# Projections, row products and buffer homes in another order in a four-layer graph kernel

### Which function is being tuned?

```python
x = layernorm(x + L0(x, adj))            # normalised, gated adjacency times x
# L1: three GCN layers, then an output projection
h = relu(adj @ (x @ W0 + b0)); h = relu(adj @ (h @ W1 + b1)); h = relu(adj @ (h @ W2 + b2))
x = layernorm(x + (h @ Wout + bout) * nodemask)
# L2: the transposed adjacency
support = x @ weight
x = layernorm(x + einsum('bmn,bmo->bno', adj, support) + bias)
x = layernorm(x + L3(x, adj))            # adj @ x, weight, batch norm over all graphs
```

### Which lines change?

In the third GCN layer the first two blocks are projected after step 3 instead of step 8 of block 2's aggregate. Row products 0 to 3 move from behind step 3 of block 3's aggregate to behind step 13 of block 2's. Product 4 now stands inside block 3's aggregate, and product 5 where product 4 stood, ahead of the last projection. The homes of loads 8 to 15 are dealt in another turn, with what each load waits for; the next graph's first loads wait for 14 products of the graph before instead of 11 (`OPEN_L2` only offsets the counter `l2_used`).

```diff
--- before.py
+++ after.py
@@ -261,9 +261,9 @@
         col_flat = col_ring[:, :, :, :].rearrange("p q t c -> p (q t c)")
         L2_SLOTS = tuple((buf[:, 0:HC2], buf[:, HC2:N]) for buf in (row_flat, col_flat, k_slot[:, 0, :], k_slot[:, 1, :]))\
             + ((xs32, y[:, :]), (ht[:, 0:HC2], ht[:, HC2:N]))
-        L2_HOME = (0, 1, 4, 2, 0, 1, 4, 2, 3, 5, 0, 2, 3, 5, 2, 3)
+        L2_HOME = (0, 1, 4, 2, 0, 1, 4, 2, 0, 3, 5, 1, 2, 0, 3, 5)
         L2_TURN = tuple(L2_HOME[:i].count(h) for i, h in enumerate(L2_HOME))
-        L2_BEFORE = {4: 0, 5: 1, 6: 2, 7: 3, 10: 4, 11: 7, 12: 8, 13: 9, 14: 11, 15: 12}
+        L2_BEFORE = {4: 0, 5: 1, 6: 2, 7: 3, 8: 4, 11: 5, 12: 7, 13: 8, 14: 9, 15: 10}
 
         PRODS = KP
 
@@ -297,7 +297,7 @@
 
         OPEN = 1
         OPEN_K = 2
-        OPEN_L2 = 7
+        OPEN_L2 = RING
 
         def start_at_one(eng, *opened):
             for s in opened:
@@ -358,7 +358,7 @@
             sp.dma_start(w0row, w0[C - 1, :].partition_broadcast(P)).then_inc(consts_in, 16)
             with sp.Fori(0, B) as b:
 
-                sp.wait_ge(l2_used, b * T - 5 + OPEN_L2)
+                sp.wait_ge(l2_used, b * T - 2 + OPEN_L2)
                 sp.wait_ge(y_out, (b + 1) * 16)
                 sp.dma_start(x0[:, :], x_in[bass.ds(b, 1), :, :].rearrange("a p n -> p (a n)")).then_inc(x_in_done, 16)
                 for q in range(Q):
@@ -381,9 +381,9 @@
                         sp.wait_ge(y_out, (b + 2) * 16)
                     elif i == 3:
                         sp.wait_ge(agg, aggs(b, 1, Q))
-                    elif i == 8:
+                    elif i == 9:
                         sp.wait_ge(agg, aggs(b, 2, Q))
-                    elif i == 9:
+                    elif i == 10:
                         sp.wait_ge(proj, b * 2 * EPI + 4 + OPEN)
                     else:
                         sp.wait_ge(l2_used, b * T + L2_BEFORE[i] + 1 + OPEN_L2)
@@ -666,24 +666,25 @@
                 aggregate(b, 1, 3)
                 messages(b, 2, 2)
                 first_aggregates(b, 2, [[lambda: messages(b, 2, 3)], []])
-                aggregate_part(b, 2, 2, 0, HALF)
+                aggregate_part(b, 2, 2, 0, 3)
                 pe.wait_ge(msg_f, (b + 1) * 2 * Q)
                 for c in range(2):
                     pe.wait_ge(relu, (b * LAYERS + 2) * Q + c + 1)
                     project(1, wouts[:, :], c)
-                aggregate_part(b, 2, 2, HALF, T)
-
-                aggregate_part(b, 2, 3, 0, 4)
+                aggregate_part(b, 2, 2, 3, 14)
                 pe.wait_ge(e_x, b * 2 * EPI + 2 + 1)
                 for i in range(4):
                     row_product(b, i)
+                aggregate_part(b, 2, 2, 14, T)
+                aggregate_part(b, 2, 3, 0, 4)
                 pe.wait_ge(relu, (b * LAYERS + 2) * Q + 3)
                 project(1, wouts[:, :], 2)
+                row_product(b, 4)
                 aggregate_part(b, 2, 3, 4, T)
-                row_product(b, 4)
+                row_product(b, 5)
                 pe.wait_ge(relu, (b * LAYERS + 2) * Q + 4)
                 project(1, wouts[:, :], 3)
-                for i in range(5, T):
+                for i in range(6, T):
                     if i == HALF:
                         pe.wait_ge(e_x, b * 2 * EPI + 2 + 2)
                     row_product(b, i)
```

### What did one profiled run look like?

How to read it: one execution, slowest core, us unless ns; L and a number is a source line. 1 busy time by engine, 2 the same in 40 slices (tenths; PEclk the granted TensorE clock), 3 DMA queues, 4 the chain that set the end, 5 groups by cost and what they waited for, 6 DMA issues and landing times.

```text
span 2445.0 us, 41563 instructions
## 1 busy us (share of the span) xinstructions
PE 2148.4 (88%) x12690; PEld 998.7 (41%) x12788; DVE 1298.6 (53%) x2629; ACT 947.7 (39%) x1959; POOL 609.0 (25%) x596
## 2 busy tenths in 40 slices
PE   4889899998999989998999989999899989999800
PEld 2344344443445434453445434454344534454300
DVE  7940288314972179511982149721795119821179
ACT  5830177103751058311771037510583117710111
POOL 2510044101540034200441014400342004410055
PEclk9999999999999999999999999999999999999955
DMA  8920788028951489117880289414891178802431
GB/s 237 322 82 18 258 275 277 27 74 278 302 173 44 163 280 312 55 43 271 275 263 27 86 276 303 163 44 174 268 307 61 43 265 278 266 27 79 154 146 69
DMA packets 338026, 431.58 MB, mean 177 GB/s; under 512 B 17267, under 2 KB 280437, under 8 KB 323445
## 3 DMA queue, kind: packets, MB, share of 16 engines
q1 hardware_dynamic: 335200, 420.31, 51.9%
q10 hardware_dynamic: 2708, 9.44, 1.2%
HBM read 417.11 MB, written 12.58 MB: 176 GB/s over the span
## 4 chain that ended last, share of the span: by engine, by line
PE 73%; DVE 9%; DMA 8%; issue 5%; ACT 2%; POOL 1%; SPq 0%; ACTq 0%; DVEq 0%; POOLq 0%
PE acc L525 14%; PE side L417 9%; PE acc L480 9%; PE acc L482 9%; PE acc L481 9%; PE acc L428 8%; PE acc L543 7%; DMA pair<-adj 4%; DMA col_ring<-adj 3%; PE side L420 2%; PE side L470 2%; DVE at L941 1%; PE side L450 1%; PE side L435 1%; ACT gate L727 1%
## 5 line engine op out<-in xcount | busy, mean ns | idle before, releaser
L1340 POOL TENSOR_TENSOR pair<-pair,gate 128x512 f32<-128x512 f32 x256 | 326.2, 1274 | 650.4 <-DVE pair L940 622.6
L525 PE MATMUL acc<-at,xs 128*64 128x512 f16 x3072 | 396.6, 399 | 41.9 <-DVE xs L1049 34.7
L417 PE MATMUL side<-ident,col_ring 128*128 128x128 f32 x2048 | 338.9, 289 | 89.5 <-DVE at L941 39.5
L480 PE MATMUL acc<-at,pair 128*128 128x512 f16 (+1 forms) x1024 | 388.3, 379 | 0.0
L481 PE MATMUL acc<-at,pair 128*128 128x512 f16 (+1 forms) x1024 | 388.1, 379 | 0.0
L482 PE MATMUL acc<-at,pair 128*128 128x512 f16 (+1 forms) x1024 | 388.1, 379 | 0.0
L724 ACT ACTIVATE at<-side 128x512 f32 (+1 forms) x512 | 306.0, 598 | 195.3 <-PE side L417 168.0
L417 PEld LDWEIGHTS side<-ident,col_ring 128*128 128x128 f32 x2048 | 218.1, 142 | 378.5 <-issue 196.0
L941 DVE TENSOR_TENSOR at<-side,at 128x512 f32 (+1 forms) x512 | 349.4, 682 | 0.0
L727 ACT ACTIVATE gate<-side 128x512 f32<-128x512 f32 x512 | 305.0, 596 | 0.1
L428 PE MATMUL acc<-pair,v 128*64 128x512 f32 x1024 | 273.5, 618 | 12.3 <-POOL v L1353 6.2
(11 more groups left out here) (156 smaller groups left out, 2068.8 us busy)
## 6 DMA issues: line engine op xcount, KB each, us to landing
col_ring<-adj SPq DMA_DIRECT2D x512, 256.0 KB, 5.0
row_ring<-adj SPq DMA_DIRECT2D x128, 512.0 KB, 5.6
ht<-adj SPq DMA_DIRECT2D x128, 512.0 KB, 5.6
pair<-adj SPq DMA_DIRECT2D x56, 1024.0 KB, 6.6
row_ring<-adj SPq DMA_DIRECT2D x24, 1024.0 KB, 6.1
col_ring<-adj SPq DMA_DIRECT2D x16, 1024.0 KB, 6.8
ht<-adj SPq DMA_DIRECT2D x16, 1024.0 KB, 6.1
xs<-adj SPq DMA_DIRECT2D x16, 512.0 KB, 4.9
```

Of the source, the lines that this page charges most:

```text
L417: mm = nc.tensor.transpose(turn[:, q % 2, t * P:(t + 1) * P], col_ring[:, q, t, :], ident[:, :])
L480: nc.tensor.matmul(out_c, hi, at_q(0, j, c), start=start, stop=False)
L525: mm = nc.tensor.matmul(acc[g * C:(g + 1) * C, home, :], xs[:, i, part_ * C:(part_ + 1) * C], at[:, h, i, c:c + W], start=(first and n == ...
L1340: nc.gpsimd.tensor_tensor(k, k, gate[:, 0, :], ALU.mult).then_inc(k_done[q], 1)
```

### How fast was the old version?

| what | value |
|---|---|
| time, median of 3 runs | 2447.7 us (2446.26 to 2449.11) |
| profiled execution, its own time | 2446.84 us |
| its span in the profile | 2445.0 us |
| TensorE (PE) busy | 2148.4 us, 88% of the span |
| VectorE (DVE) / ScalarE (ACT) busy | 1298.6 us / 947.7 us |
| share of PE in the chain that ended last | 73% |
| share of DMA in that chain | 8% |
| mean granted TensorE clock | 0.964 |

### Faster or slower?

The kernel now needs 0.54% less time.

The changed kernel took 2430.1 us (median of 4 runs, 2428.98 to 2431.43) against 2446.98 us of the kernel before beside it (2445.07 to 2449.11): ratio 0.9946, 95% interval 0.9921 to 0.9972. It is 16.9 us faster by the medians, about 2.1 us in each of the eight graphs. The span of the profiled execution is 2427.2 us instead of 2445.0.

What follows compares the result with a forecast made beforehand. TensorE was taken to bound the stretch, waiting for adjacency loads in the second half of the row products. The last product ending at 1146.3 instead of 1148.2 saves some 1.9 us a graph, 15 in all: 2432 us, range 2423 to 2442.

Steps and rivals of the forecast that it cites:

- the direction and the sum: Whole kernel: faster, at chance 0.86, by some 1.9 us a graph or 15 us in all, to 2432 us.
- The spacing of backed-up loads: Tail of the row products: adjacency loads that are backed up land 2.5 us apart.
- The last product: End of the fourth graph's row products: load 15 lands near 1144.4, so it ends at 1146.3 instead of 1148.2.
- the new wait for x: After products 6 and 7: they fill the gap only to 1128.8, so 1.6 us of waiting takes back part of the gain.
- 1124.15 and 6.1: Fourth graph: the last projection's start, 1124.15 instead of 1122.29, and the 6.1 us from its start until x is ready.
- the 1130.4 of the text: Fourth graph, behind the last projection: the time at about which x was forecast to be ready.
- the next graph's first loads "in time": Start of the next graph: loads issued after the fourteenth product, later than before, still seem to land for its first transposes.
- the way to a slower kernel that the prediction named: Start of the next graph: later loads land behind it and, with the wait for x, give about 2454 us; slower 0.06.

### Why was the prediction right?

**The main cause, stated outright.** What sets the end of a graph is the adjacency loads left when the last aggregate ends, at about 2.45 us for each 1 MB. The change leaves seven instead of eight: the fifth product stands inside the last aggregate and frees `row_ring`, and the ninth load is given that home, so in the fourth graph it leaves at 1113.46, 7.8 us ahead of that aggregate's end, instead of at 1120.53, as it ended. Neither half does it: with the new homes (and the later first loads) alone the kernel took 2444.5 us against 2448.58 of the kernel before in the same set of runs, with the new order alone 2463.2 us. With the new homes and only the fifth and sixth product moved it took 2428.61 us against 2447.9 of the kernel before, the whole gain.

**Right: the direction and the sum.** Forecast were 2432 us and 15 us less; measured were 2430.1 us and 16.9 less. The spacing of backed-up loads was read as 2.5 us; after the change the last three products start 2.43 and 2.47 us apart (1138.39, 1140.82, 1143.29). The last product was forecast to start near 1144.4 and did so at 1143.29, though that graph had begun its third GCN layer about 1.1 us earlier than in the trace before, so the two agree to 0.1 us. That the total came as close is partly luck: up to the projection behind the last product the change saves 20.6 us, not 15, and a loss of 2.9 us that the sum had put at nothing stands against it (both below).

**Right in size, wrong in effect: the new wait for x.** It was forecast at 1.6 us a graph, taking back part of the gain; it measured 1.54, 12.2 us in all. (The terms, 1124.15 and 6.1, make 1130.25 for x and not the 1130.4 of the text; the wait would be 1.45.) But with the sixth product put behind the last projection that wait vanished, and the kernel took 2429.56 us, no faster than can be told. The waits for loads had grown from 9.3 to 17.9 us, the projection waited 0.7 us a graph for its block, and the way from the last aggregate to the end of the products was no shorter (194.4 us over eight graphs, against 192.4). Here, where the last loads come at a fixed spacing, a wait ahead of them cost nothing.

**Wrong: the next graph's first loads "in time".** The prediction put the later first loads at no cost, since they would land in time for the first transposes; so it took a transpose to need only its column block. That landed at 1146.3, but the transpose started at 1153.77, 8.62 us behind the start of the projection that follows the last product, where the kernel before had 5.52. What it waited for, as the trace reads, was code: one instruction packet of 0.02 MB began at 1150.9, when the first loads' traffic ran out, and the transpose came 2.9 us behind that, a distance of 2.8 to 3.0 us at all six returns to the loop's top. The Trainium skill, "Runtime: NRT & Kernel Launch", section "Instruction fetch mechanics", says that a taken branch to code outside the window held forces a DMA fetch before the engine goes on. The trace agrees: the transpose is the first work at the top of the loop, and in the first graph, which enters that code without a jump, it stands 4.53 us behind the projection in both kernels. The cost, from the projection to the first adjacency product and summed over the graphs, was 2.9 us (73.5 instead of 70.6). With the later first loads alone, in the kernel before, it was 73.2; in the changed kernel with the next graph's x and columns sent two products sooner it fell to 70.9. So the way to a slower kernel that the prediction named, late first loads, was there, but through the code behind them, and at 2.9 us it took back about a seventh of what the change saves ahead of it.

**What adds up and what doesn't.** From the first filler matmul behind layer 0 to the projection behind the last product, starts of the timeline summed over eight graphs, the change saves 20.6 us (1396.1 to 1375.5; the first graph counted from the span's start), and gives back the 2.9: 17.7 of the span's 17.8 us. Of the 20.6, waits of the row products are 14.3. The rest wasn't taken apart. Some of it lies in how a wait is counted: from the end of the product before, 1.89 to 1.94 us behind its start, while products that don't wait start 1.72 us apart. So each of the 16 waits that went (41 to 25) stands for about 0.2 us more, some 3 us by this estimate.

**Rivals that fell.** That later first loads relieve the last adjacency loads: with them alone the kernel before stayed at 2447.08 us against 2448.58, and its waits for `pair` at 32.2 us. That the earlier projection and four earlier products bring the gain: without them it was all there.

### What carries over to other kernels?

Where a phase ends on a saturated load stream, count the loads still to be issued when the phase begins and look for one that can go out earlier: here one megabyte moved ahead was worth about 2 us a round, and a compute wait of 1.5 us ahead of the stream was worth nothing. A buffer's turn and the place of the work that frees it are one decision; changed apart, one was worth a quarter of the gain, barely clear of noise, and the other was a loss. Work at the top of a loop may need its code as well as its data, and here that code came behind the loads sent for it.

### What did the runs show of the hardware?

- Backed-up loads of 1 MB (128 x 2048 x 4 bytes, 1.049 million bytes) were used 2.47 us apart, which is 425 GB/s. The Trainium skill, "DMA: Bandwidth & Descriptors", section "Specifications", gives 435 GB/s as the ceiling of the fabric; the trace agrees, it comes to within 3%.
- At the loop's top TensorE's first transpose follows the start of a 0.02 MB instruction packet by 2.8 to 3.0 us, at six returns in each of three kernels, and that start moves with the data loads sent ahead of it: 5.75 us behind the projection that follows the last product in the changed kernel's fourth graph, 3.8 with the columns sent earlier. The profile books this as "issue". When the fetch was asked for is not in the trace, so whether it queues behind the loads or is asked for late stays open.
